# Second experts' weights split in advance and gathered split; graph rows moved to ScalarE in one more group of four

**Profile.** How to read it: one execution, slowest core, us unless ns; L and a number is a source line. 1 busy time by engine, 2 the same in 40 slices (tenths; PEclk the granted TensorE clock), 3 DMA queues, 4 the chain that set the end, 5 groups by cost and what they waited for, 6 DMA issues and landing times. The chain is left out here.

```text
span 2768.1 us, 44830 instructions
## 1 busy us (share of the span) xinstructions
PE 2267.2 (82%) x14214; PEld 1878.4 (68%) x14219; DVE 1672.9 (60%) x2962; ACT 1105.1 (40%) x2379; POOL 997.9 (36%) x1108
## 2 busy tenths in 40 slices
PE   5797994556749963999999959899898978697885
PEld 4697883444528843999999947688797566486771
DVE  6544575999966625666666638567311477545775
ACT  3222212777843323666666622211222322424550
POOL 0677776666642002222333314000000055304655
PEclk9899997999879996999999989999799989899995
DMA  7211553000032212322425224111210010213646
GB/s 237 80 51 51 174 187 123 7 7 7 7 155 93 93 62 92 137 82 86 148 57 209 88 88 137 47 52 38 73 31 8 16 61 24 100 31 99 195 139 190
DMA packets 103619, 246.45 MB, mean 89 GB/s; under 512 B 36105, under 2 KB 40969, under 8 KB 100817
## 3 DMA queue, kind: packets, MB, share of 16 engines
q1 hardware_dynamic: 66000, 152.21, 15.8%
q0 software_dynamic: 37232, 90.62, 10.7%
q10 hardware_dynamic: 272, 2.10, 0.2%
HBM read 243.87 MB, written 79.63 MB: 117 GB/s over the span
## 5 line engine op out<-in xcount | busy, mean ns | idle before, releaser
L2889 POOL DMA_INDIRECT rec_dram<-rec,rec_place x256 | 273.1, 1067 | 88.5 <-issue 82.5
L838 PE MATMUL graph_psA<-graph_cols,graph_row 128*128 128x512 f16 x384 | 126.6, 414 | 145.5 <-DVE graph_row L811 120.1
L1933 PE MATMUL expertsA__psH<-expertsA__xh,expertsA__w1h 128*128 128x256 f32 x736 | 208.5, 283 | 9.5 <-DVE expertsA__w1l L1873 7.1
L1933 PE MATMUL expertsA__psH<-expertsA__xh,expertsA__w1l 128*128 128x256 f32 x736 | 207.6, 282 | 0.0
L1933 PE MATMUL expertsA__psH<-expertsA__xl,expertsA__w1h 128*128 128x256 f32 x736 | 207.4, 282 | 0.0
L808 DVE TENSOR_SCALAR graph_cols<-graph_number,graph_rec 128x512 f16<-128x512 f16 x384 | 179.4, 487 | 0.0
L1945 PE MATMUL expertsA__psY<-expertsA__w2h,expertsA__hh 128*128 128x512 f32 x368 | 147.9, 402 | 5.9 <-issue 5.9
L843 PEld LDWEIGHTS graph_psB<-graph_bias,graph_row 128*128 128x128 f32 x768 | 127.0, 209 | 33.8 <-issue 9.1
L747 POOL TENSOR_TENSOR graph_bias<-graph_hot,graph_rec 128x256 f32<-128x256 f16 x192 | 120.0, 625 | 81.4 <-DVE graph_hot L804 68.3
L1933 PEld LDWEIGHTS expertsA__psH<-expertsA__xh,expertsA__w1h 128*128 128x128 f32 x736 | 140.4, 191 | 11.1 <-issue 7.3
L838 PEld LDWEIGHTS graph_psA<-graph_cols,graph_row 128*128 128x128 f16 x384 | 25.8, 103 | 177.5 <-issue 175.9
(11 more groups left out here) (654 smaller groups left out, 7120.8 us busy)
## 6 DMA issues: line engine op xcount, KB each, us to landing
ys_dram<-expertsA__y SPq DMA_DIRECT2D x23, 512.0 KB, 2.8
ys_dram<-expertsB__y SPq DMA_DIRECT2D x23, 512.0 KB, 2.9
nmean_adj<-adj_dram SPq DMA_DIRECT2D x16, 512.0 KB, 3.7
av_dram<-aproj_av SPq DMA_DIRECT2D x8, 528.0 KB, 3.1
attn_v<-av_dram SPq DMA_DIRECT2D x8, 528.0 KB, 6.8
sort_owner<-key_dram SPq DMA_DIRECT2D x2, 2048.0 KB, 17.7
X<-in_x SPq DMA_DIRECT2D x1, 4096.0 KB, 33.5
rec_dram<-rec,rec_place POOLq DMA_INDIRECT x256
```

What stands on the lines that cost most here:

```text
L838: pe.matmul(psA[n][:, :], row16[:, n, i], cols[:, n, i], start=(i == 0), stop=(i == 1))
L1933: mm = pe.matmul(psH[(u * FC + f) % RING][:, 0:BLK], a[:, c, n], b[:, c], start=(c + k == 0), stop=(c == DC - 1 and k == 2))
L2889: pool.indirect_dma_start(out=G.rec_dram, out_offset=bass.IndirectOffsetOnAxis(ap=G.rec_place[:, j:j + 1], axis=0), in_=G.rec[:, j], in_of ...
```

**Old kernel.**

- median of 3 runs: 2775.19 us (2770.97 to 2776.02)
- profiled execution: 2769.89 us, span of its profile 2768.1 us
- granted TensorE clock, mean: 0.919
- PE busy: 2267.2 us (82%)
- DVE (VectorE) busy: 1672.9 us (60%)
- ACT (ScalarE) busy: 1105.1 us (40%)
- POOL (GpSimd) busy: 997.9 us (36%)
- mean DMA rate: 89 GB/s
- graph phase, matmuls: 467.5 to 796.0 us
- first experts, matmuls: 1078.9 to 1636.0 us
- second experts, matmuls: 2507.3 to 2700.2 us
- combine, first gather to last sum: 2707.8 to 2764.5 us

**Task.**

```python
# L0, graph bias: for each of 32768 edges
attn = attn.at[b_idx, loc_src, loc_dst].add(edge_attr @ We + be)
# L0, first experts: hidden width 1024
h = gelu(einsum('nd,edh->enh', xf, W1) + b1[:, None, :])
o = einsum('enh,ehd->end', h, W2) + b2[:, None, :]
y = einsum('ne,end->nd', comb, o)
# L1, second experts: hidden width 256, beside two shared experts
hr = gelu(einsum('td,efd->etf', t, rw1) + rb1[:, None, :])
oe = einsum('etf,edf->etd', hr, rw2) + rb2[:, None, :]
routed = einsum('etd,te->td', oe, cw)
return shared + routed
```

**Modification.**

- Graph: ScalarE makes `row16` in three groups of four, VectorE in the fourth.
- While the first experts run, each of their 23 tiles also loads one 128x1024 block of the second experts' weights, splits it (ScalarE the high part, VectorE the rest) and stores both parts to a DRAM table. 16 blocks cover all; the last 7 tiles do the last block again. Rows of a table hold the high part, the rest and the bias together (2050 and 2560 elements).
- Second experts: a new function gathers such rows straight into two buffers for `w1` and two for `w2`; a tile's weights are skipped where the expert is that of two tiles before. Tokens of tile g+4 are gathered once tile g+2 is transposed. Nothing is split but the tokens and the hidden values, and the bias is added from the gathered row.
- The combining phase has no bias matmul, a ring of 8 instead of 4, unrolled loops, and its indices are read in place instead of copied.
- The router of the second experts no longer forms `comb` nor splits the first expert's weights. The first experts' output buffer `y` is single instead of double.

```diff
-                if k % 2:
+                if k % 4:
                     act.activation(row16[:, k % RING], far[:, k % 2], ACT.Relu, scale=-1.0, bias=1.0
-                                   ).then_inc(S.row16_odd, 2)
+                                   ).then_inc(S.row16_act, 2 if k % 4 == 1 else 1)
...
+                    if k % 4 == 0:
                         dve.tensor_scalar(row16[:, n, i], number16[:, 0:P], rec[:, u, c + i, 8:9], None,
-                                          ALU.is_equal).then_inc(S.row16_even, 1)
+                                          ALU.is_equal).then_inc(S.row16_dve, 2)
...
-                pe.wait_ge(*((S.row16_odd, g + 1 + BASE) if k % 2 else (S.row16_even, g + 2 + BASE)))
+                pe.wait_ge(*((S.row16_act, g + 1 + BASE) if k % 4 else (S.row16_dve, g + 4 + BASE)))
...
+            pool.wait_ge(S.slotted, 6 + BASE)
+            if shared:
+                for dst, table, sem in ((E.w1, G.bw1_dram, S.sw_w1_first), (E.w2, G.bw2_dram, S.sw_w2_first)):
+                    pool.indirect_dma_start(out=dst[0][:, :].bitcast(F32), out_offset=None, in_=table,
+                                            in_offset=bass.IndirectOffsetOnAxis(ap=G.wnew[:, 0:1], axis=0)
+                                            ).then_inc(sem, 16)
...
-            def gates():
-                for k, dst in enumerate((G.comb, part1)):
-                    st.did(dve.tensor_tensor(dst[:, :, :], onehot[:, :, k * NT:(k + 1) * NT].rearrange("p e t -> p t e"),
-                                             G.gate[:, :, k].unsqueeze(2).to_broadcast([P, NT, EXPERTS]), ALU.mult))
-                st.wait()
-                st.do(dve.tensor_tensor(G.comb[:, :, :], G.comb[:, :, :], part1[:, :, :], ALU.add))
...
-                sl.did(dve.memset(same[:, 0:1], 0.0))
-                sl.do(dve.tensor_tensor(same[:, 1:NST], bg.bucket[:, 1:NST], bg.bucket[:, 0:NST - 1], ALU.is_equal))
+                lag = 2 if shared else 1
+                sl.did(dve.memset(same[:, 0:lag], 0.0))
+                sl.do(dve.tensor_tensor(same[:, lag:NST], bg.bucket[:, lag:NST], bg.bucket[:, 0:NST - lag],
+                                        ALU.is_equal))
...
+            units = [w["B_W1"], w["B_W2"]]
+            split = [a.rearrange("(n p) f -> p n f", p=P) for a in (G.bw1_dram, G.bw2_dram)]
+            sp.dma_start(G.bw1_dram[:, 2 * 1024:], w["B_b1"]).then_inc(S.tails_out, 16)
+            for e in range(EXPERTS):
+                sp.dma_start(G.bw2_dram[e * P:(e + 1) * P, 2 * 1024:], w["B_b2"][e].partition_broadcast(P)
+                             ).then_inc(S.tails_out, 16)
...
+            def load_later(g):
+                n = min(g, 2 * EXPERTS - 1)
+                sp.dma_start(later[:, :], units[n // EXPERTS].rearrange("(e p) f -> e p f", p=P)[n % EXPERTS]
+                             ).then_inc(S.later_in, 16)
+
             def store(g, u):
+                n = min(g, 2 * EXPERTS - 1)
+                sp.wait_ge(S.later_lo, done(g) + BASE)
+                for k, part in enumerate((later_h, later_l)):
+                    sp.dma_start(split[n // EXPERTS][:, n % EXPERTS, k * 1024:(k + 1) * 1024],
+                                 part[:, :].bitcast(F32)).then_inc(S.later_out, 16)
+                if g + 1 < NST:
+                    load_later(g + 1)
                 sp.wait_ge(S.y_ready, done(g, 2) + BASE)
-                sp.dma_start(ys_dram[:, bass.ds(g, 1), :, :].rearrange("p a j d -> p (a j) d"),
-                             y[:, u]).then_inc(stored[u], 16)
-
-            loop(sp, NST, store)
+                sp.dma_start(ys_dram[:, g], y[:, :, :]).then_inc(stored[u], 16)
+            load_later(0)
+            for g in range(NST):
+                store(g, g % 2)
+            sp.wait_ge(S.later_out, 32 * NST + BASE)
...
+                act.wait_ge(S.later_in, g * 16 + 16 + BASE)
+                act.wait_ge(S.later_out, g * 32 + BASE)
+                act.activation(later_h[:, :], later[:, :], ACT.Copy).then_inc(S.later_hi, 1)
...
+                dve.wait_ge(S.later_hi, g + 1 + BASE)
+                dve.tensor_tensor(later_l[:, :], later[:, :], later_h[:, :], ALU.subtract).then_inc(S.later_lo, 1)
...
+        @block.gpsimd
+        def _(pool):
+            for t in range(NT):
+                if t >= RING:
+                    pool.wait_ge(x_ready, t - RING + 1 + BASE)
+                for k in range(TOPK):
+                    pool.indirect_dma_start(
+                        out=y[:, t % RING, k], out_offset=None, in_=G.ys_dram,
+                        in_offset=bass.IndirectOffsetOnAxis(ap=G.place[:, k * NT + t:k * NT + t + 1], axis=0)
+                        ).then_inc(y_in[t % RING], 16)
+
+        @block.vector
+        def _(dve):
+            for t in range(NT):
+                dve.wait_ge(y_in[t % RING], 32 * (t // RING + 1))
+                dve.scalar_tensor_tensor(out=G.X[:, t], in0=y[:, t % RING, 0], scalar=G.gate[:, t, 0:1], in1=G.X[:, t],
+                                         op0=ALU.mult, op1=ALU.add).then_inc(x_first, 1)
+                dve.wait_ge(x_first, t + 1 + BASE)
+                dve.scalar_tensor_tensor(out=G.X[:, t], in0=y[:, t % RING, 1], scalar=G.gate[:, t, 1:2], in1=G.X[:, t],
+                                         op0=ALU.mult, op1=ALU.add).then_inc(x_ready, 1)
...
+def split_experts(nc, G, w, E):
...
+        @block.gpsimd
+        def _(pool):
+            def gather(dst, table, index, sem, **bound):
+                pool.indirect_dma_start(out=dst, out_offset=None, in_=table,
+                                        in_offset=bass.IndirectOffsetOnAxis(ap=index, axis=0), **bound
+                                        ).then_inc(sem, 16)
+            bound = dict(bounds_check=EXPERTS * P - 1, oob_is_err=False)
+
+            def rows(g):
+                if g < NST:
+                    pool.wait_ge(S.t_done, g - 1 + BASE)
+                    for j in range(2):
+                        gather(E.xs[:, g % 2, j], G.hn_dram, G.tok[:, 2 * g + j:2 * g + j + 1], xs_in[g % 2])
+
+            def first_weights(g):
+                if g < NST:
+                    if g >= 2:
+                        pool.wait_ge(S.hid_done, (g - 1) * FC + BASE)
+                        pool.wait_ge(S.gelu_done, (g - 1) * FC + BASE)
+                    gather(E.w1[g % 2][:, :].bitcast(F32), G.bw1_dram, G.wnew[:, g:g + 1], w1_in[g % 2], **bound)
+
+            def second_weights(g):
+                if g < NST:
+                    if g >= 2:
+                        pool.wait_ge(S.y_ready, (g - 1) * 2 + BASE)
+                    gather(E.w2[g % 2][:, :].bitcast(F32), G.bw2_dram, G.wnew[:, g:g + 1], w2_in[g % 2], **bound)
+            first_weights(1)
+            second_weights(1)
+            rows(2)
+            rows(3)
+            first_weights(2)
+            for g in range(NST - 2):
+                rows(g + 4)
+                first_weights(g + 3)
+                second_weights(g + 2)
...
+        def _(dve):
+            def rest_x(g):
+                dve.wait_ge(S.x_hi, g + 1 + BASE)
+                dve.tensor_tensor(xl[:, g % 2], psT[:, :, :], xh[:, g % 2], ALU.subtract).then_inc(S.x_lo, 1)
...
+            def outputs(g):
+                u = g % 2
+                if g >= 2:
+                    dve.wait_ge(stored[u], (g // 2) * 16 + BASE)
+                for j in range(2):
+                    dve.wait_ge(S.y_done, g * 2 + j + 1 + BASE)
+                    dve.tensor_tensor(y[:, u, j], psY[j][:, :], E.w2[u][:, TAIL:TAIL + D].bitcast(F32), ALU.add
+                                      ).then_inc(S.y_ready, 1)
+            rest_x(0)
+            rest_x(1)
+            rest_h(0)
+            for g in range(NST):
+                if g + 2 < NST:
+                    rest_x(g + 2)
+                if g + 1 < NST:
+                    rest_h(g + 1)
+                outputs(g)
...
+        def _(pe):
+            def transposes(g):
+                if g >= 2:
+                    pe.wait_ge(xs_in[g % 2], g // 2 * 32)
+                if g:
+                    pe.wait_ge(S.x_lo, g + BASE)
+                for c in range(DC):
+                    for j in range(2):
+                        mm = pe.transpose(psT[:, c, j * P:(j + 1) * P], E.xs[:, g % 2, j, c * P:(c + 1) * P], G.ident[:, :])
+                mm.then_inc(S.t_done, 1)
+
+            def hidden(g):
+                u = g % 2
+                pe.wait_ge(S.x_lo, g + 1 + BASE)
+                if g:
+                    pe.wait_ge(w1_in[u], (g + 1) // 2 * 16)
+                for f in range(FC):
+                    if g >= 2:
+                        pe.wait_ge(S.gelu_done, (g - 2) * FC + f + 1 + BASE)
+                    for c in range(DC):
+                        n = c * F + f * P
+                        for k, (a, b) in enumerate(((HI, xh), (LO, xh), (HI, xl))):
+                            mm = pe.matmul(psH[u * FC + f][:, 0:BLK], E.w1[u][:, a + n:a + n + P], b[:, u, c],
```

(161 more changed lines are left out.)

119 lines of the change are left out of this document (36 added, 83 removed).

**After the run.** New time over old: 0.9866, so faster.

The changed kernel takes 2737.8 us in the median of 4 runs (2733.63 to 2740.85), the kernel before 2775.61 us (2770.97 to 2776.07): 37.8 us less, a ratio of 0.9866 with a 95% interval of 0.9849 to 0.9884. The profiled executions are 29.0 us apart (spans of 2768.1 and 2739.1 us), because that of before was among the shortest of its kernel and that of after the longest. The trace therefore shows where time went, and the medians how much of it there was.

The account below looks back on a forecast made before the run. It took VectorE to bound the graph phase, TensorE the first experts and transfers, newly, the second experts. Graph 20, second experts 14, combining 12 and router 2, less 3 for the extra split, gave 45 us: 2730 us, range 2708 to 2756.

Parts of the forecast that it names:

- graph phase: Graph matmuls: VectorE is the bound, its row one-hots are halved, and 20 of 30 us are counted as saved.
- Second experts: Second experts: weights already split, transfers become the new bound, 179 us against 193 before, 14 us saved.
- Combining: Combining phase: 32 gathers no longer wait for the copied index; from 57 us, 12 us saved.
- the step that failed: First experts: the extra split falls into idle time of ScalarE and VectorE, since TensorE bounds them; costs 3 us.
- The slower outcome: Queued weight fetches and late ScalarE cost the experts 35 us, graph gains nothing, 2790 us; chance of slower 0.04.
- Router: Router of the second experts: the dropped split and gates give 2 us.

**Why the prediction was right in direction and wrong in one term.**

The prediction was 2730 us, a gain of 45 us, by five terms. The kernel takes 2737.8 us, a gain of 37.8 us, inside the stated range of 2708 to 2756 us. That the total came so near is in part luck: in the traces the graph phase and the second experts gained 6 us more each than predicted, and the first experts lost 15 to 21 us more.

- **Main cause of the outcome.** VectorE was busy for all 240.00 of 240 us in the middle of the graph phase, and the change takes half of its row one-hots off it, those of 48 of the 192 groups. TensorE's waits for them fell from 120.1 to 82.5 us. This part alone took the kernel from 2776.7 to 2752.7 us, 24.0 us (18 to 29 by the interval); with it undone, everything else in the change together was worth only 6.5 us (2773.85 to 2767.32 us). The prediction counted 30 us of busy time and took 20 of them, as ScalarE would come close behind. The phase shrank by 26.1 us in the trace of the changed kernel and by 18.6 us in that of the graph part alone; VectorE stayed the bound, with ScalarE busy for 201.30 of 220 us. The granted clock isn't the cause: from 520 to 740 us it was 0.95 before and 0.92 with the graph part undone, and both took 328 us for the phase.
- **Second experts.** The prediction was 14 us, with transfers as the new bound; the stretch shrank from 192.9 to 172.9 us, 20.0 us. The mechanism is right in part of the tiles: with the weights fetched for two tiles only it took 155.6 us and every tile 6.5 us, while in the changed kernel, behind the start, 8 intervals from tile to tile are still 7.9 to 9.4 us. The size was off for two reasons. I took 321 GB/s as the ceiling, from a share of 0.57 at 183 GB/s with rows of 2 and 4 KB. With rows of 8 and 10 KB the transfers made 367 GB/s at a share of 0.96, which is 382 GB/s at full share. The 41.7 MB of GpSimd's queue less 11.0 MB of tokens are 13 fetches of 2.36 MB; I had guessed 14. And I added the transfers up over the whole stretch: with 382 GB/s and 13 fetches the same sum would give 144 us, less than the 155.6 us that the stretch took with almost no fetches. The transfers bound only the slow tiles.
- **Combining.** Predicted 12 us, measured 11.5 us (67.9 to 56.4 us from the last output matmul to the end). That several parts changed at once here wasn't taken apart.
- **First experts: the step that failed.** It read "the extra split in the first experts falls into idle time of ScalarE and VectorE, since TensorE bounds them, and costs 3 us". The phase lost 24.1 us, 557.1 to 581.2. The sentence was true of what it looked at: with all the split work but no transfer beside it, the phase took 556.8 us and every tile 23.39 us. It left out the loads and stores that come with the split. With the transfers but almost no split work the phase took 574.4 us, 17.3 us over the kernel before, and with the transfers left out for the last 7 tiles only, the slow tiles among these lost 8.7 of their 10.0 us of excess. The slower outcome that the prediction had allowed for, over 1 us a tile, was to come from ScalarE being late with the split, and not from the transfers. (Its sum was wrong too: 35 us lost in the experts, with 12 and 2 us still gained elsewhere, give 2796 and not 2790 us.) I had priced the new work by the engines that do it, and had even costed the DMA of the second experts, but not that of the phase that pays for them. The phase's mean DMA share was only 0.31; the harm is in the tiles with a new expert, where 4 MB of weights have to land between two uses of the same buffer. In the kernel before, the 23 us around 1144 and 1167 us already had shares of 0.44 and 0.64.
- Of the 24 us, 17.0 us are idle time of TensorE. For the other 7 us the traces give only a hint: in the changed kernel the granted clock was 0.94 from 1128 to 1154 us and again from 1154 to 1181 us, a mean between its lower and its higher level, right after waits of 3.16 and 2.73 us, and 1.00 in the same place of the kernel without transfers. The amount itself varies: two more kernels with the same code for this phase, one with the graph part undone and one with fewer fetches in the second experts, took 575.1 and 577.3 us. The loss is thus 18 to 24 us. The 574.4 us of the kernel with transfers alone lie close to that, so no run shows that the split work adds to the loss.
- **Router.** 2 us were predicted for the dropped split and gates. The stretch that holds it became 3.7 us longer, but with the graph part alone, which doesn't touch it, it was 875.2 us too (871.3 before), so neither can be read from single profiles.

The Trainium skill, in "DMA: Bandwidth & Descriptors", section "Issuing engines are not separate DMA queues", says that transfers started by the scalar, sync or gpsimd engine all run on the same 16 DMA engines and interleave. The traces agree: with 42.5 instead of 11.0 MB of SyncE's queue in 500 us, GpSimd's weight gathers landed after a median of 6.3 instead of 2.2 us and 15.0 instead of 12.2 us at the longest, and in the kernel with the split work but no such transfers after 2.4 and 12.3 us. Whether they lost bandwidth or waited behind other packets wasn't taken apart.

Net, the split in advance took 20.0 us off the second experts and cost 24.1 us in the first; in the kernel with the graph part undone, which has the same code for both, it was 21.0 against 18.0 us. It was worth next to nothing, and what the kernel gained outside the graph phase came from combining (11.5 and 10.6 us).

**What to carry to other kernels.**

Work moved into another phase's idle time brings its transfers along: price them against the moment when that phase needs its own data, not against its mean DMA share. Here 31 MB, moved into a phase with a mean share of 0.31, cost 18 to 24 us, all of it in the nine intervals around a change of expert, and 7 of the 23 transfers were repeats that nothing needed. Where one engine is busy all the time, as VectorE in the graph phase, moving work to a neighbour with a fifth of its time free pays for a good part of what is moved: of some 30 us of busy time taken off VectorE, 18.6 to 26.1 us came off the phase.

**What the runs showed of the hardware that was not expected.**

- A gain in one phase depends on more than its own code: the graph phase with the same instructions took 309.9 us in the kernel with the graph part alone and 302.4 or 302.5 us in all five kernels that have the rest of the change as well. GpSimd's product lasted 705 against 634 ns and VectorE's one-hot 341 against 239 ns. The Trainium skill, in "SBUF — State Buffer", section "SBUF: two separate sides", says that GpSimd and VectorE in some of its modes share a pair of ports that one of them holds for a whole instruction. That both grew in the kernel with the graph part alone agrees with it; but in the kernel before the one-hot took 317 ns beside a product of 624 ns. What shifted their meeting wasn't tested, and the cause stays open.
- The rate for a given share of the DMA engines wasn't a constant: 367 GB/s at a share of 0.96, or 382 at full share, in the second experts with rows of 8 and 10 KB in the mix; 183 GB/s at 0.57, or 321, with rows of 2 and 4 KB there before; 257 GB/s at 0.82, or 313, in the combining phase of the changed kernel with rows of 2 KB. Longer rows go with higher rates here, but the row length wasn't varied by itself.
